# Four layers in one launch: work at the seams between layers moved one stage ahead, gates turned ahead, normalised value in PSUM

### Which function is being tuned?

```python
x = x + gru(_gn(x))            # 196 steps, then a projection Wp
x = x + attention(_gn(x))      # 12 heads of 16, relative positions, per image of 196 tokens
x = x + experts(_gn(x))        # 8 experts, the best 2 of each token, and a shared gated one
x = x + attention(_gn(x))      # as the second, other weights

def _gn(v, G=32, eps=1e-05):   # mean and variance of each image over groups of 6 channels
    g = v.reshape(B_, H_, W_, G, C_ // G)
    return ((g - mean(g)) / sqrt(var(g) + eps)).reshape(v.shape)
```

### What does the change do?

- `gru_out`: three buffers for the split state (were two); VectorE there fills the padding rows of layer 1's `xh`, which were filled at the start of layer 1.
- Attention: `xn`, the normalised value that the low part is taken from, lies in PSUM.
- Layer 1 loads the averages of `route` at its end; `route` loads the constants of `mixture` in its middle.
- `mixture`: all eight gate tiles are turned and kept before mixing, in eight buffers (were four, two tiles ahead); layer 3's weights and averages are loaded, and ScalarE and GpSimd split the weights, ahead of mixing. Layer 3 gets them as `ahead` and loads x before its other inputs.

```diff
 class GroupNorm:
-    def load_x(self, sp, x_dram):
-        for n, loaded in enumerate(self.x_chunk):
+    def load_x(self, sp, x_dram, chunks=None):
+        for n in range(len(self.x_chunk)) if chunks is None else chunks:
...
 def gru_out(...):
-        sh, sl = s.sb("sh", [128, 2, 2, TB], f32r), s.sb("sl", [128, 2, 2, TB], f32r)
+        sh, sl = s.sb("sh", [128, PARTS, 2, TB], f32r), s.sb("sl", [128, PARTS, 2, TB], f32r)
...
-                    if n >= 2:
-                        act.wait_ge(summed, 2 * n - 2)
-                        act.wait_ge(low, n - 1)
+                    if n >= PARTS:
+                        act.wait_ge(summed, 2 * (n - PARTS) + 2)
+                        act.wait_ge(low, n - PARTS + 1)
...
             @block.vector
             def _(dve):
+                dve.memset(xh[CP:, :, :].bitcast(f32), 0.0).then_inc(padded, 1)
+                dve.wait_ge(padded, 1)
+                dve.memset(xh[CP:CP + 1, 0, :].bitcast(f32), 1.0).then_inc(padded, 1)
...
 def attention_layer(...):
         norm = GroupNorm(s, lambda block, cols: x_raw[:CP, block, cols], xh, xl,
-                         place=v[:, EARLY_V:, :].rearrange("p i c -> p (i c)"), moments=given, taken=taken,
+                         place=v[:, EARLY_V:, :].rearrange("p i c -> p (i c)"), in_psum=ps[:, REL0_BANK:REL0_BANK + 2, :], moments=given, taken=taken,
...
                     if x_here is None:
-                        norm.load_x(sp, x_in)
+                        norm.load_x(sp, x_in, (0, 1))
                         sp.dma_start(const[:, :], ins["attention_const"]).then_inc(const_in, 16)
                         sp.dma_start(pick_raw[:, :, :], ins["pick"]).then_inc(pick_in, 16)
                     load_weights()
+                    if x_here is None:
+                        norm.load_x(sp, x_in, (2, 3))
...
+                for place, source in extra:
+                    sp.dma_start(place, source).then_inc(extra_in, 16)
...
-                if ahead is None:
+                if padded is None:
                     pool.memset(xh[CP:, :, :].bitcast(f32), 0.0).then_inc(pad_ready, 1)
                     pool.wait_ge(pad_ready, 1)
-                else:
-                    pool.memset(xh[CP:, 1, :].bitcast(f32), 0.0).then_inc(pad_ready, 1)
-                    pool.wait_ge(pad_ready, 2)
-                pool.memset(xh[CP:CP + 1, 0, :].bitcast(f32), 1.0).then_inc(row_ready, 1)
-                pool.wait_ge(row_ready, 1)
+                    pool.memset(xh[CP:CP + 1, 0, :].bitcast(f32), 1.0).then_inc(row_ready, 1)
+                    pool.wait_ge(row_ready, 1)
...
-                if ahead is not None:
-                    dve.memset(xh[CP:, 0, :].bitcast(f32), 0.0).then_inc(pad_ready, 1)
...
 def route(...):
-                sp.dma_start(avg[:, :], ins["group_avg"]).then_inc(avg_in, 16)
-                sp.dma_start(avg_out[:, :, :, :], ins["avg_out128"]).then_inc(avg_in, 16)
...
+                    if i == HALVES // 2:
+                        for place, name in zip(choices, ("dispatch", "first")):
+                            sp.dma_start(place[:ins[name].shape[0], :], ins[name]).then_inc(choices_in, 16)
...
 def mixture(...):
-                sp.dma_start(const[:, :], ins["dispatch"]).then_inc(const_in, 16)
-                sp.dma_start(first[:TH, :], ins["first"]).then_inc(const_in, 16)
...
                 for n in range(3):
                     sp.wait_ge(stored[n], 32 * ((NT - n + 2) // 3))
+                for raw_part, name in zip(l3_raw, ("wqk", "wv", "wo")):
+                    sp.dma_start(raw_part, ins["l3_" + name]).then_inc(l3_in, 16)
+                sp.dma_start(ahead["avg"]["avg"][:], ins["avg128"]).then_inc(l3_avg_in, 16)
+                sp.dma_start(ahead["avg"]["avg_out"][:], ins["avg_back"]).then_inc(l3_avg_in, 16)
...
+                for n, (whole, high, low) in enumerate(zip(l3_raw, l3_parts[0::2], l3_parts[1::2])):
+                    pool.wait_ge(l3_high, n + 1)
+                    pool.tensor_tensor(low, whole, high.bitcast(f32), ALU.subtract).then_inc(l3_low, 1)
...
-                for n in range(2):
+                for n in range(NT):
                     turn_gates(n)
                 pe.wait_ge(bias_ready, 1)
                 for n in range(NT):
-                    if n + 2 < NT:
-                        turn_gates(n + 2)
+                    pe.wait_ge(gates_kept, n + 1)
...
                 def keep_gates(n):
                     act.wait_ge(gates_turned, n + 1)
-                    if n >= 4:
-                        act.wait_ge(biased, n - 3)
-                    act.activation(gate_cols[:3 * E, n % 4, :], ps[:3 * E, 4 + n % 4, :TB], ACT.Copy).then_inc(gates_kept, 1)
+                    act.activation(gate_cols[:3 * E, n, :], ps[:3 * E, 4 + n % 4, :TB], ACT.Copy).then_inc(gates_kept, 1)
 
-                keep_gates(0)
-                keep_gates(1)
+                for n in range(NT):
+                    keep_gates(n)
+                act.wait_ge(l3_in, 48)
+                for whole, high in zip(l3_raw, l3_parts[0::2]):
+                    act.activation(high, whole, ACT.Copy).then_inc(l3_high, 1)
                 for i in range(HALVES):
                     n, j = i // GROUP, i % GROUP
-                    if j == 0 and n + 2 < NT:
-                        keep_gates(n + 2)
...
 def build(nc, ins, out):
+        third = Ahead(nc, "l3")
+        later = dict(weights=third.weights(), avg=dict(avg=third.place(AT_AVG, 2, 2, 128), avg_out=third.place(AT_AVG + 512, 2, CB, CP)))
...
-        attention_layer(nc, "l3", ..., given=moments)
+        attention_layer(nc, "l3", ..., given=moments, ahead=later)
```

More of the change, by code:

```diff
@@ L116, in load @@
         self.load_x(sp, x_dram)
-    def load_x(self, sp, x_dram):
-        for n, loaded in enumerate(self.x_chunk):
+    def load_x(self, sp, x_dram, chunks=None):
+        for n in range(len(self.x_chunk)) if chunks is None else chunks:
+            loaded = self.x_chunk[n]
             cols = slice(n * self.CHUNK * T, (n + 1) * self.CHUNK * T)
@@ L583, in _, with gru_out @@
                     act.activation(tn[:, b, :], cand[:, b, :], ACT.Tanh).then_inc(tn_ready, 1)
-def gru_out(nc, state, wo, x_sb, x_dram, stored, moments, w_raw, w_parts):
+def gru_out(nc, state, wo, x_sb, x_dram, stored, moments, w_raw, w_parts, xh):
+    PARTS = 3
     with Scope(nc, "go") as s:
-        sh, sl = s.sb("sh", [128, 2, 2, TB], f32r), s.sb("sl", [128, 2, 2, TB], f32r)
+        sh, sl = s.sb("sh", [128, PARTS, 2, TB], f32r), s.sb("sl", [128, PARTS, 2, TB], f32r)
+        padded = s.sem("padded")
         taken = Moments(s, moments, s.sb("stats", [128, CB, B, 6]), (CP, CP))
@@ L599, in part @@
         def part(x, n):
-            return x[:, n % 2, :, :].rearrange("p k (b t) -> p k b t", b=2)
+            return x[:, n % PARTS, :, :].rearrange("p k (b t) -> p k b t", b=2)
         with nc.Block() as block:
@@ L629, in _ @@
                         product3(pe, ps[:CP, i % 4, :TB], lambda k: wo[0][:, k, m, :], lambda k: wo[1][:, k, m, :],
-                                 lambda k: sh[:, n % 2, k, :], lambda k: sl[:, n % 2, k, :]).then_inc(summed, 1)
+                                 lambda k: sh[:, n % PARTS, k, :], lambda k: sl[:, n % PARTS, k, :]).then_inc(summed, 1)
             @block.gpsimd
@@ L635, in _ @@
                     pool.wait_ge(high, n + 1)
-                    if n >= 2:
-                        pool.wait_ge(summed, 2 * n - 2)
+                    if n >= PARTS:
+                        pool.wait_ge(summed, 2 * (n - PARTS) + 2)
                     pool.tensor_tensor(part(sl, n), whole(n), part(sh, n).bitcast(f32), ALU.subtract).then_inc(low, 1)
@@ L672, in gru_layer @@
                 [(raw[0][:, :, :, :], ins["l1_wqk"]), (raw[1][:, :, :], ins["l1_wv"]), (ahead["avg"]["avg"], ins["group_avg"])])
-            gru_out(nc, state, wo, x_sb, y_out, x_stored, moments, raw, ahead["weights"])
+            gru_out(nc, state, wo, x_sb, y_out, x_stored, moments, raw, ahead["weights"], ahead["xh"])
 HALVES = 2 * B
@@ L712 @@
 AT_AVG = AT_V + 1728
+AT_AVERAGES = 8192
 AT_QKA = AT_V + 2 * B * C
@@ L736, in weights, with attention_layer @@
         return parts
-def attention_layer(nc, tag, ins, x_in, y_out, qk_dram, rel_dram, sums_dram, rec_dram, given=None, kept=None, taken=None, ahead=None, x_here=None, x_stored=None):
+def attention_layer(nc, tag, ins, x_in, y_out, qk_dram, rel_dram, sums_dram, rec_dram, given=None, kept=None, extra=(), taken=None, ahead=None, x_here=None, x_stored=None):
     IMAGES = PAIRS * B
@@ L752, in attention_layer @@
         arena = Arena(nc, s, f"{tag}_arena", ATTENTION)
-        xh, xl = arena.place(0, CB, N, dt=f32r), arena.place(2 * N, CB, N, dt=f32r)
+        padded = ahead.get("xh") if ahead else None
+        xh, xl = arena.place(0, CB, N, dt=f32r) if padded is None else padded, arena.place(2 * N, CB, N, dt=f32r)
```

(72 more changed lines are left out.)

### What did one profiled run look like?

The page is one execution under the profiler, slowest core; times in us unless marked ns, Lnnn a source line. Parts: engine busy times, 40 slices in busy tenths (PEclk is TensorE's granted clock), DMA queues, the critical chain, the costliest instruction groups (busy, mean ns, idle before and its releaser), DMA issues. The chain is left out here.

```text
span 1839.9 us, 51750 instructions
## 1 busy us (share of the span) xinstructions
PE 1492.8 (81%) x19315; PEld 1277.3 (69%) x19315; DVE 1280.1 (70%) x4447; ACT 971.2 (53%) x1987; POOL 858.7 (47%) x1077
## 2 busy tenths in 40 slices
PE   4768888888874887889876899899976597888977
PEld 4767777777763776767765667688863586776766
DVE  7877777777767566878866674544435846788874
ACT  3633333333343567878924234555532556788872
POOL 3722222222245056879952111566630415787984
PEclk9955555555567899999985579999985788999998
DMA  3000000000011596667215204223234459666712
GB/s 85 3 18 4 4 4 4 4 4 4 4 35 48 169 256 152 145 154 147 52 48 167 96 25 160 85 90 93 87 90 126 141 141 265 154 150 149 143 28 57
DMA packets 72178, 165.21 MB, mean 90 GB/s; under 512 B 17938, under 2 KB 43162, under 8 KB 69436
## 3 DMA queue, kind: packets, MB, share of 16 engines
q1 hardware_dynamic: 66556, 149.05, 30.7%
q0 software_dynamic: 5376, 12.85, 2.3%
HBM read 93.84 MB, written 67.42 MB: 88 GB/s over the span
## 5 line engine op out<-in xcount | busy, mean ns | idle before, releaser
L1063 POOL TENSOR_TENSOR l_arena<-l_arena,l_arena 98x784 fp32r<-98x784 f32 x192 | 355.1, 1864 | 100.6 <-PE l_ps L1172 65.4
L513 PE MATMUL gru_ps_r<-gru_hp,gru_wp 128*128 128x16 f16 x3920 | 199.0, 176 | 67.8 <-DVE gru_hp L488 67.8
L513 PEld LDWEIGHTS gru_ps_r<-gru_hp,gru_wp 128*128 128x128 f16 x3920 | 149.6, 105 | 88.2 <-DVE gru_hp L488 88.2
L1364 DVE TENSOR_REDUCE l_ps<-l_ps 98x4 f32<-98x784 f32 x192 | 187.5, 977 | 8.4 <-PE l_ps L1133 2.8
L566 POOL TENSOR_TENSOR gru_kept<-gru_keep,l0s_state 128x32 f32<-128x32 f32 x196 | 49.5, 253 | 304.8 <-ACT gru_keep L581 304.8
L513 PE MATMUL gru_ps_n<-gru_hp,gru_wp 128*128 128x16 f16 x3920 | 191.2, 174 | 0.0
L1171 PE MATMUL l_ps<-l_arena,l_arena 128*66 128x196 f32 x768 | 161.6, 264 | 24.4 <-POOL l_arena L1063 24.3
L579 ACT ACTIVATE gru_reset<-gru_ps_r,gru_unscale 128x32 f32<-128x32 f32 x196 | 56.5, 288 | 216.5 <-PE gru_ps_r L513 216.5
L1299 ACT ACTIVATE l_arena<-l_ps 98x784 fp32r<-98x784 f32 x192 | 158.6, 826 | 4.7
L1302 ACT ACTIVATE l_arena<-l_ps 98x784 f32<-98x784 f32 x192 | 157.1, 818 | 0.0
L1172 PE MATMUL l_ps<-l_arena,l_arena 128*66 128x196 f32 x768 | 154.9, 255 | 0.0
(11 more groups left out here) (390 smaller groups left out, 4580.2 us busy)
## 6 DMA issues: line engine op xcount, KB each, us to landing
l_arena<-qk SPq DMA_DIRECT2D x96, 294.0 KB
qk<-l_arena SPq DMA_DIRECT2D x48, 392.0 KB, 6.1
rel<-l_arena SPq DMA_DIRECT2D x24, 686.0 KB
l_arena<-rel SPq DMA_DIRECT2D x48, 343.0 KB
qk<-l_arena SPq DMA_DIRECT2D x12, 784.0 KB, 8.7
l_arena<-in_experts_dram SPq DMA_DIRECT2D x8, 1152.0 KB, 7.6
l_arena<-x SPq DMA_DIRECT2D x24, 294.0 KB, 6.4
l_arena<-x SPq DMA_DIRECT2D x24, 196.0 KB, 2.7
```

The lines of the kernel that those rows point to most:

```text
L513: last = pe.matmul(out[:, b, B * m:B * m + B], wp[:, wi, g, m, :], hp[:, b, part, B * k:B * k + B], start=False, stop=True, skip_group_che ...
L1063: pool.tensor_tensor(pl[:TH, g % 2, :, :], p32[:TH, g % 2, :, :], ph[:TH, g % 4, :, :].bitcast(f32), ALU.subtract).then_inc(pl_ready, 1)
L1364: dve.tensor_reduce(m, ps[:TH, S_BANK:S_BANK + 2, :TB].rearrange("p c (h k) -> p c h k", h=2), AXIS.X, ALU.max).then_inc(mx_ready, 1)
```

### What were the times without the change?

| what | us |
|---|---|
| device time, median of 3 (1855.97 to 1860.99) | 1857.47 |
| the profiled execution's own time | 1841.73 |
| its span | 1839.9 |
| layer 0's output block (`gru_out`), about 526 to 561: ScalarE L615, GpSimd L638, one of each a tile | 1.59, 2.28 |
| the same block: VectorE a tile, L650 twice, L254, L258 | 0.56 x 2, 1.14, 0.38 |
| layer 1, VectorE memset L1343 ahead of its statistics, at 562.45 | 2.67 |
| layer 3, VectorE, splits of the weights L263, L265, from 1431.08 | 2.70, 3.43, 0.35, 0.56 |
| layer 3, first VectorE L177 (normalising) at | 1438.63 |
| window 1361 to 1422 (mixing): busy PE, DVE, ACT | 39.59, 30.90, 15.05 |
| the same window: TensorE's granted clock | 0.54 |

### What did the forecast say?

The kernel was taken as stages divided by barriers, bound at the seams by one engine or transfer, so savings add up. Terms 11 + 12 + 9.5 + 3 + 1.5 + 3 = 40 us gave 1818 us, range 1806 to 1832.

### Did it help?

The edit saved 2.5% of the run time.

| what | before | after |
|---|---|---|
| device time, median, us | 1856.72 (1854.28 to 1860.99, 4 runs) | 1810.74 (1803.51 to 1812.63, 4 runs) |
| ratio, 95% interval | | 0.9754 (0.9731 to 0.9777) |
| profiled execution, us | 1841.73 | 1809.11 |
| its span, us | 1839.9 | 1807.3 |

What follows compares the result with a forecast made beforehand.

Steps and rivals of the forecast that it cites:

- rival forecast of 1864 us: Both normalising stages: PSUM writes, 0.1 us each on 64, make VectorE the limit, later waits absorb the rest; slower chance 0.02.
- Mixing: Mixing in the expert mixture: with all gates turned first, TensorE sets the pace, six groups 2.2 us shorter, about 11 us.
- Into layer 3: Start and normalising of layer 3: normalising waits only for x's first chunk, 9 us; with PSUM, together 12 us.
- Avoided there: 5 us, less about 2: Layer 3's normalising: PSUM avoids VectorE's stretching by GpSimd, 5 us, less about 2 for the slower write.
- Into layer 1: Start and normalising of layer 1: memset gone, 2.7 us; stretch shrinks about 9, less 2; together 9 or 10 us.
- Into the expert mixture: Start of `mixture`: the 5.70 us wait for constants becomes a barrier's, 3 us less.
- `route`: Start of `route`: the averages are already there, saving 1.5 us.
- Layer 0's output block: Output block after the GRU: third buffer uncouples ScalarE, GpSimd and TensorE; VectorE's 2.6 us a tile rules; 3 us saved.

### Why was the prediction right?

The prediction was 1818 us, in a range of 1806 to 1832, as a sum of 40 us saved at six seams; measured were 1810.74 us and 46 us. The main cause of the gain is that at the seams between layers engines no longer wait for each other or for transfers: the touched stages of the two traces are 44.7 us shorter together. The parts of the two attention layers behind ScalarE's table load for the exponentials, 310 to 311 us each, moved by 0.6 us. So nothing was absorbed later, as a rival forecast of 1864 us had it, in which slower writes into PSUM rule and later waits take back what the seams save.

- Mixing, 11 us forecast: TensorE's 4.5 us should replace a turn of 6.7 us a group. The mechanism is right, the size a little high. The stage fell from 61.4 to 51.3 us, and with the gates turned two groups ahead again, and nothing else changed, it took 61.5 us and the kernel 1822.09. The forecast counted six groups at 2.2 us; the trace of before has five such spacings, 11 us, and after the change the first group begins 1.0 us later behind the last expert output (9.5 us against 8.5).
- Into layer 3, 12 us forecast (9 for the start, 5 less 2 for the write into PSUM): 15.4 measured. The start gave 10.6, since the forecast wait for the first chunk of x, to about 6.5 us into the layer, didn't come: normalising began at 5.5 us. With layer 3 loading and splitting its own weights again it began at 16.1 us, and the kernel took 1821.88.
- **The term that was mis-sized** is the value in PSUM in layer 3: "Avoided there: 5 us, less about 2". In the old order of work it was worth 3.1 us in layer 3, as forecast (90.9 to 87.8 us from the last small instruction ahead of the normalising to ScalarE's table load, with that part alone added to the kernel before). In the new order it is worth 12.5: with the value back in SBUF the same stretch took 98.6 us instead of 86.1, and the kernel 1833.01. The earlier start had moved the normalising under GpSimd's memset and copies, which it used to follow. Taken as separate terms, 9 and 3, they hid that the first is mostly lost without the second: with the value in SBUF the stretch is 98.6 us against 90.9 in the kernel before, 7.7 us of the 10.6 given back.
- Into layer 1, 9.5 us forecast: 2.9 + 6.8 = 9.7 measured. The memset gone gave 2.9. One SBUF instruction ahead of the normalising was stretched from 0.19 to 2.40 us beside GpSimd's copies, which now start earlier; without that the term would have been about 12, by an estimate from these two durations.
- Into the expert mixture, 3 forecast, 2.8 measured; `route`, 1.5 forecast, 2.1 measured. Both were read from the two traces alone, not tried apart.
- Layer 0's output block, 3 us forecast: 4.7 measured. VectorE's pace was 2.4 us a tile, not 2.6. With two buffers instead of three, 4.4 us of it came back in the trace (24.5 against 20.1 us from the first addition to layer 1).

That GpSimd stretches VectorE was an inference from neighbouring rows. It was shown by holding GpSimd's copies and splits back with the value in SBUF: in layer 1 the longest of 32 normalising instructions fell from 3645 to 380 ns. The Trainium skill, SBUF — State Buffer, section "Who interferes with whom", says that VectorE and GpSimd share one pair of SBUF ports, that `tensor_scalar` can take it in its two-port mode, that an instruction with two SBUF inputs contends with GpSimd's reads, and that one with at most one SBUF input outside those modes doesn't contend. The traces agree: with the value in PSUM the first instruction took 470 to 481 ns and the subtraction, now with one SBUF input, 346 to 359 ns beside a working GpSimd; with it in SBUF they took up to 3645 and 3636 ns.

The profile hid 13 us of the gain: the expert blocks took 184.8 us in the profile of the kernel before and 201.8 in that of the changed one. In the kernel before with only the value moved to PSUM they took 202.2, so the difference isn't the change's. It fits that the profiled execution of before (1841.73 us) lay 15 us under the median of its timed runs; that those runs had the longer loop is an inference, as they have no trace.

### What carries over to other kernels?

Where an engine is freed to start earlier, look at what then runs beside it: here the earlier start of layer 3 with the value in SBUF was worth 2.9 us (10.6 less the 7.7 given back), the value in PSUM alone 3.1, and both together 15.4, because the start had moved into GpSimd's copies. A VectorE instruction far above its median with GpSimd busy in the same microseconds is a candidate for one operand in PSUM, even if its median grows by 0.1 us. And before the spans of two profiles are subtracted, cut both at the same events: an untouched stage differed by 17 us here.

### What did the runs show of the hardware that was not expected?

- A memset on GpSimd, which reads nothing, also held up VectorE's `tensor_scalar` in SBUF: 2644 ns beside it, 375 by the median. In the changed kernel the same memset ran from 1411.16 to 1413.87 beside four of them into PSUM, which took 1.64 us together.
- A stretched instruction of VectorE ended just behind GpSimd's. In layer 3 with the value in SBUF the first three normalising instructions ended 0.11 us after GpSimd's memset and its two copies, one after each, and took 2.64, 2.94 and 2.85 us. Beside a row of long GpSimd instructions VectorE got through about one of its own for each.
- GpSimd was hardly slowed in these meetings: in layer 1 its two copies of 3136 columns took 5.54 us with VectorE stretched (value in SBUF), with VectorE unstretched (value in PSUM) and alone (held back). The most that was seen is 5.87 us, in the kernel before, beside VectorE's splits of layer 3's weights. Nearly all the waiting was VectorE's.
- The loop of 56 expert blocks, with an indirect gather and an indirect scatter each, took 185 us in one profile and 202 to 206 us in seven, the kernel before with only the value in PSUM among them. What chooses stays open; it wasn't tried.
